# A gated depooling and feed-forward kernel: index work by groups of four batches, context work handed over between engines, and half of the low parts by a product

### Which function is being tuned?

```python
def _hnet_depool(h, h_patch_full, patch_lens):
    bidx = jnp.cumsum(patch_lens, axis=1) - 1
    boundary_mask = boundary_mask.at[jnp.arange(bsz)[:, None], bidx].set(1)
    x = h_patch / dt[..., None]
    a = jnp.exp(dt[:, :, None] * A[None, None, :])
    u = (dt * bcoef)[:, :, None, None] * x4
    _, s = jax.lax.associative_scan(comb, (a_b, u), axis=1)
    plug = jnp.clip(jnp.cumsum(boundary_mask, axis=1) - 1, 0, plen - 1)
    return depool[jnp.arange(bsz)[:, None], plug] + h
...
    h = rmsnorm(embeds, g_res)
    h = jnp.einsum('bld,ed->ble', h, W_in) + b_in
    h_patch = rmsnorm(patch_embeds, g_init)
    return _hnet_depool(h, h_patch, patch_lens)
...
    base = jnp.einsum('bsd,od->bso', x, W) + b
    correction = jnp.einsum('bsr,or->bso', jnp.einsum('bsd,dr->bsr', x, V_r), C)
    return base + correction
...
x = x + jnp.tanh(g_xattn[0]) * _L0_xattn_ref(_layernorm(x, axis=-1), ctx_2048, mask_BxS2_if0, ...)
x = x + jnp.tanh(g_ffn[0]) * _L0_ffn_ref(_layernorm(x, axis=-1), L0_ffn_W, L0_ffn_b, L0_ffn_V_r, L0_ffn_C)
```

### Which lines change?

- The one-hots, the counts and the patch numbers are made for batches 0 to 3 first (`one_hots(0)`, `boundaries(0)`), and for batches 4 to 7 inside the loop. The counts lie in spare columns of the `dp_ps` bank in place of `t2_ps`.
- The context row scaling `u`, which DVE did in one pass over three operands, is now a POOL product with the gain (`gain_ctx`) and an ACT copy with the scale (`scale_ctx`). The low part of `dp` moves from POOL, which read a copy that ACT made, to DVE, which reads PSUM (`dp_low`); the ACT copy is gone. The gate factor goes into the decay matrix on POOL.
- The low part of x1^T of odd halves is no longer a DVE subtraction. TensorE adds the negative identity times the high part to `t2_ps`, and ACT copies the rest (`low2`). Even halves stay on DVE.
- Some instructions ahead of the loop stand in another order, and the transposes of half 0 come before the loop.

```diff
-        count_ps = t2_ps[:].rearrange("p a b -> p (a b)")[:, 0:2 * 4 * LO]
-        total_ps = t2_ps[:, 3, 0:2]
-        mean1_ps, corr_ps, mean2_ps, flag_ps = a_ps[1][:, 0, :], b_ps[0], b_ps[1][:, 0, :], b_ps[0][0:1, 0, 0:1]
+        count_ps, total_ps, flag_ps = dp_ps[:, D:D + 4 * LO], dp_ps[:, D + 128:D + 130], dp_ps[0:1, D + 160:D + 161]
+        mean1_ps, corr_ps, mean2_ps = a_ps[1][:, 0, :], b_ps[0], b_ps[1][:, 0, :]
...
             def load_ctx(b):
-                wait(sp, "u_done", b - 3)
+
+                wait(sp, "ctx_sqd", b - 3)
+                wait(sp, "cg_done", b - 3)
                 sp.dma_start(ctx_sb[:, b % 4, :], ctx[b, 0:P, :]).then_inc(ctx_in[b], 16)
...
-            def dp_parts(b):
+            def scale_ctx(b):
+                if b == 0:
+                    wait(act, "ctx_r", 1)
+                else:
+                    wait(act, "s1_done", ready1(b))
+                wait(act, "cg_done", b + 1)
+
+                wait(act, "dp_mm", b)
+                A.activation(u_sb[:], cg_sb[:, b % 2, :], ACT.Copy, scale=s1[:, b, TPB:TPB + 1]).then_inc(s["u_done"], 1)
+
+            def dp_high(b):
                 wait(act, "dp_mm", b + 1)
 
                 wait(act, "g_done", 2 * b - 2)
-                wait(act, "dpl_done", b)
                 A.copy(dp_hi[:, b % 2, :], dp_ps[:, 0:D]).then_inc(s["dph_done"], 1)
-                A.copy(dp_f[:], dp_ps[:, 0:D]).then_inc(s["dpf_done"], 1)
 
             def high2(i):
                 wait(act, "t2_done", i + 1)
 
                 wait(act, "b_done", i - 1)
                 A.copy(x1t_hi[:, i % 2], t2_ps[:]).then_inc(s["hi2"], 1)
+
+            def low2(i):
+
+                wait(act, "lo2_mm", (i + 1) // 2)
+                A.copy(x1t_lo[:, i % 2], t2_ps[:]).then_inc(s["lo2"], 1)
...
-            act.wait_ge(s["gb_in"], 16)
-            A.mul(gb_sb[:], gb_sb[:], tg[:, 0:1]).then_inc(s["gb_scaled"], 1)
-            act.wait_ge(s["gb_scaled"], 1)
-            A.copy(bias_rows[:], b1_b).then_inc(s["bias_hi"], 1)
             act.wait_ge(s["w1_ready"], 1)
             A.copy(w1_hi[:], w1_f[:]).then_inc(s["w1_hi_ready"], 1)
-            high1(1)
+            act.wait_ge(s["gb_in"], 16)
+            A.activation(bias_rows[:], b1_b, ACT.Copy, scale=tg[:, 0:1]).then_inc(s["bias_hi"], 1)
             act.wait_ge(s["ranks_in"], 16)
             A.mul(c_g[:], c_sb, tg[0:R, 1:2]).then_inc(s["c_gated"], 1)
+            scale_ctx(0)
+            high1(1)
             root1_half(0)
-            dp_parts(0)
+            dp_high(0)
             act.wait_ge(s["second_in"], 16)
             A.mul(w2_s[:], w2_raw, tg[:, 1:2]).then_inc(s["w2_scaled"], 1)
+            A.mul(b2_b, b2_b, tg[:, 1:2]).then_inc(s["b2_scaled"], 1)
             high1(2)
-            A.mul(b2_b, b2_b, tg[:, 1:2]).then_inc(s["b2_scaled"], 1)
             root1_half(1)
-            high1(3)
             scale(1)
+            act.wait_ge(s["ident_made"], 2)
+            A.mul(neg_ident[:], ident[:], -1.0).then_inc(s["neg_made"], 1)
+            high2(0)
+            root2(0)
             ctx_squares(1)
             ctx_root(1)
-            root1(1)
+            high1(3)
             act.wait_ge(s["w2_ready"], 1)
             A.copy(w2_hi[:], w2_f[:]).then_inc(s["w2_hi_ready"], 1)
+            root1(1)
             high1(4)
             scale(2)
+            scale_ctx(1)
...
-                    dp_parts(b + 1)
+                    dp_high(b + 1)
                 if i % 2 == 1 and b + 2 < B:
                     root1(b + 2)
+                if i % 2 == 0 and i <= H:
+                    low2(i - 1)
                 if i + 2 < H:
                     scale(i + 2)
+                if i % 2 == 0 and b + 1 < B:
+                    scale_ctx(b + 1)
...
+            def dp_low(b):
+                wait(dve, "dph_done", b + 1)
+                V.tensor_tensor(dp_lo[:, b % 2, :], dp_ps[:, 0:D], dp_hi[:, b % 2, :].bitcast(F32), ALU.subtract
+                                ).then_inc(s["dpl_done"], 1)
...
+            def one_hots(n):
+
+                for hot, part, width in ((hot_hi, bhi, HI), (hot_lo, blo, LO)):
+                    last = V.tensor_tensor(
+                        hot[:, n],
+                        part[:].rearrange("p (c b) -> p c b", b=B)[:, :, 4 * n:4 * n + 4].unsqueeze(2).to_broadcast([P, PT, width, 4]),
+                        iota_hi[:, 0:width, :].unsqueeze(1).to_broadcast([P, PT, width, 4]), ALU.is_equal)
+                last.then_inc(s["hots"], 1)
+
+            def boundaries(n):
+
+                dve.wait_ge(s["counted"], n + 1)
+                V.scalar_tensor_tensor(out=bound[:, n], in0=count_ps, scalar=1.0, in1=block_mask, op0=ALU.min,
+                                       op1=ALU.mult).then_inc(s["bounds"], 1)
+                dve.wait_ge(s["bounds"], n + 1)
+                V.tensor_reduce(bound_own[:, n], bound[:, n].rearrange("p (b l) -> p l b", b=4), AX.X, ALU.max
+                                ).then_inc(s["own"], 1)
+                dve.wait_ge(s["own"], n + 1)
+                V.tensor_tensor_scan(inrow[:, n], reset_lo[:, 0:LO], bound_own[:, n], 0.0, ALU.mult, ALU.add
+                                     ).then_inc(s["inrow"], 1)
+                dve.wait_ge(s["inrow"], n + 1)
+                V.tensor_tensor(rows_below[:, n], less, inrow[:, n, LO - 1:LO].to_broadcast([P, HI]), ALU.mult)
+                V.tensor_tensor(
+                    own_rows[:, n], same.unsqueeze(1).unsqueeze(3).to_broadcast([P, TPB, HI, LO // TPB]),
+                    inrow[:, n].rearrange("p (a j) -> p j a", j=TPB).unsqueeze(2).to_broadcast([P, TPB, HI, LO // TPB]),
+                    ALU.mult).then_inc(s["expanded"], 1)
+
+            one_hots(0)
             dve.wait_ge(s["w1_mean"], 1)
             for k in range(KB):
                 last = V.tensor_tensor(w1_f[:, k, :], w1_g[:, k, :], mean1_ps, ALU.subtract)
             last.then_inc(s["w1_ready"], 1)
             dve.wait_ge(s["ctx_std"], 1)
             V.reciprocal(s1[:, 0, TPB:TPB + 1], std1[:, 0, TPB:TPB + 1]).then_inc(s["ctx_r"], 1)
-            dve.wait_ge(s["gb_scaled"], 1)
-            scale_ctx(0)
+            dve.wait_ge(s["msk_in"], 16)
+            boundaries(0)
...
+            V.scalar_tensor_tensor(out=bias_rows[P // 2:, :], in0=b1_b[P // 2:, :], scalar=tg[P // 2:, 0:1],
+                                   in1=bias_rows[P // 2:, :].bitcast(F32), op0=ALU.mult, op1=ALU.subtract
+                                   ).then_inc(s["bias_split"], 1)
             sums1(0)
             make_pick(0)
+            dp_low(0)
             recip1_half(0)
...
             dve.sem_inc(s["t_done"], 1)
+            residual(0)
             sums1(1)
-            residual(0)
+            sums2(0)
             recip1_half(1)
             dve.wait_ge(s["w2_scaled"], 1)
             dve.wait_ge(s["w2_corr"], 1)
             V.tensor_tensor(w2_g[:], w2_s[:], corr_ps[:], ALU.add).then_inc(s["w2_gated"], 1)
+            low2(0)
             sums1(2)
-            sums2(0)
             sums1(3)
+            recip2(0)
             dve.wait_ge(s["w2_mean"], 1)
             for k in range(KB):
                 last = V.tensor_tensor(w2_f[:, k, :], w2_g[:, k, :], mean2_ps, ALU.subtract)
             last.then_inc(s["w2_ready"], 1)
             recip1(1)
-            scale_ctx(1)
-            dve.wait_ge(s["totals"], 1)
-            V.tensor_scalar(beyond[:], total_ps, float(P), None, ALU.is_gt).then_inc(s["flag_in"], 1)
-            own_part(1).then_inc(s["expanded"], 1)
-            sums1(4)
             for i in range(1, H + 2):
                 b = i // 2
-                if i <= H:
+                if 1 < i <= H and i % 2 == 1:
                     low2(i - 1)
+                if i == 1:
+                    sums1(4)
                 if i + 4 < H:
                     sums1(i + 4)
                 if i < H:
                     residual(i)
-                if i == 1:
-                    dve.wait_ge(s["flag_mm"], 1)
-                    V.tensor_copy(flag[:], flag_ps).then_inc(s["flag_set"], 1)
-                if i <= H:
+                if 1 < i <= H:
                     recip2(i - 1)
-                if i % 2 == 0 and b + 1 < B:
-                    scale_ctx(b + 1)
+                if i % 2 == 1 and b + 1 < B:
+                    dp_low(b + 1)
                 if i < H:
                     sums2(i)
                 if i % 2 == 1 and b + 1 < B:
...
+                if i == 1:
+                    one_hots(1)
+                if i == 2:
+                    boundaries(1)
...
+            def gain_ctx(b):
+                pool.wait_ge(ctx_in[b], 16)
+
+                wait(pool, "u_done", b - 1)
+                G.tensor_tensor(cg_sb[:, b % 2, :], ctx_sb[:, b % 4, 0:D], ginit_b, ALU.mult).then_inc(s["cg_done"], 1)
...
+            pool.wait_ge(s["con_in"], 16)
+            pool.wait_ge(s["tanh_done"], 1)
+            G.tensor_scalar(con[:, C_DEC:C_Q], con[:, C_DEC:C_Q], tg[:, 0:1], None, ALU.mult
```

(148 more changed lines are left out.)

40 lines of the change are left out of this document (4 added, 36 removed).

### What does the profiler show before the change?

One profiled execution on the slowest core, in us unless ns is written; L12 is line 12 of the kernel. 1 busy time (PEld: TensorE's weight loads), 2 busy tenths in 40 slices (PEclk: granted clock), 3 DMA queues, 4 the chain that ended last, 5 costly groups with the idle time before them and its releaser, 6 DMA issues.

```text
span 94.3 us, 1864 instructions
## 1 busy us (share of the span) xinstructions
PE 81.1 (86%) x598; PEld 71.8 (76%) x598; DVE 80.8 (86%) x170; ACT 53.8 (57%) x139; POOL 72.0 (76%) x69
## 2 busy tenths in 40 slices
PE   4971889973959999999997999899889999899950
PEld 1441777753859799989986998799779999798840
DVE  1489897999989979997999799979997994999960
ACT  0796608677969773965666466746674435313300
POOL 6216563699899999999998989898989975864500
PEclk9999958999999999999999999999999999999998
DMA  1999999999980085049020203020203022021153
GB/s 24 379 368 364 403 402 413 398 413 402 407 327 14 3 335 221 7 83 361 2 111 3 111 0 118 0 111 0 111 7 111 3 111 111 0 111 75 57 203 127
DMA packets 6827, 16.05 MB, mean 170 GB/s; under 512 B 896, under 2 KB 1408, under 8 KB 6816
## 3 DMA queue, kind: packets, MB, share of 16 engines
q1 hardware_dynamic: 6384, 15.44, 43.4%
q10 hardware_dynamic: 432, 0.47, 1.7%
HBM read 11.71 MB, written 4.19 MB: 169 GB/s over the span
## 4 chain that ended last, share of the span: by engine, by line
PE 47%; DVE 36%; issue 9%; POOL 2%; ACT 1%; DVEq 1%
PE a_ps L738 14%; PE b_ps L789 9%; DVE x_sb L430 8%; DVE u_sb L464 7%; PE dp_ps L798 5%; PE g_ps L776 5%; PE t_ps L764 4%; DVE bn L408 4%; DVE x1t_lo L434 3%; DVE pick L472 3%; PE b_ps L728 3%; DVE out_sb L454 3%; PE plug_ps L806 2%; PE plug_ps L807 2%; DVE hot_lo L504 2%
## 5 line engine op out<-in xcount | busy, mean ns | idle before, releaser
L673 POOL TENSOR_TENSOR xt_lo<-in_sb,xt_hi 128x512 fp32r<-128x512 f32 x16 | 21.5, 1346 | 7.4 <-ACT xt_hi L302 7.4
L668 POOL TENSOR_TENSOR out_sb<-x_sb,second_sb 128x512 f32<-128x512 f32 x16 | 21.4, 1336 | 3.0 <-DVE x_sb L430 3.0
L327 ACT CAST x1t_hi<-t_ps 128x512 fp32r<-128x512 f32 x16 | 9.4, 587 | 19.2 <-PE t_ps L764 19.2
L678 POOL TENSOR_TENSOR t_sb<-t_sb,in_sb 128x512 f32<-128x512 f32 x15 | 19.7, 1313 | 0.0
L738 PE MATMUL a_ps<-w_hi,xt_hi 128*128 128x256 f32 x60 | 18.9, 315 | 0.0
L789 PE MATMUL b_ps<-w_hi,x1t_hi 128*128 128x256 f32 x62 | 17.6, 284 | 0.0
L789 PE MATMUL b_ps<-w_lo,x1t_hi 128*128 128x256 f32 x62 | 17.5, 282 | 0.0
L789 PE MATMUL b_ps<-w_hi,x1t_lo 128*128 128x256 f32 x62 | 17.5, 282 | 0.0
L738 PE MATMUL a_ps<-w_lo,xt_hi 128*128 128x256 f32 x60 | 16.9, 281 | 0.0
L738 PE MATMUL a_ps<-w_hi,xt_lo 128*128 128x256 f32 x60 | 16.8, 281 | 0.0
L430 DVE TENSOR_TENSOR x_sb<-g_ps,t_sb 128x512 f32<-128x512 f32 x16 | 11.0, 685 | 5.4 <-PE g_ps L776 5.4
(11 more groups left out here) (117 smaller groups left out, 175.2 us busy)
## 6 DMA issues: line engine op xcount, KB each, us to landing
in_sb<-in_x SPq DMA_DIRECT2D x16, 512.0 KB, 8.6
out_x<-out_sb SPq DMA_DIRECT2D x15, 256.0 KB, 2.0
ctx_sb<-in_ctx SPq DMA_DIRECT2D x8, 256.0 KB, 6.2
second_sb<-in_second SPq DMA_DIRECT2D x1, 384.0 KB, 6.5
first_sb<-in_first ACTq DMA_DIRECT2D x1, 258.0 KB, 2.9
gb_sb<-in_gain_bias SPq DMA_DIRECT2D x1, 256.0 KB, 5.2
out_x<-out_sb SPq DMA_DIRECT2D x2, 128.0 KB, 2.1
con<-in_consts ACTq DMA_DIRECT2D x1, 131.0 KB, 4.3
```

Source lines behind the costliest of these rows:

```text
L327: A.copy(x1t_hi[:, i % 2], t2_ps[:]).then_inc(s["hi2"], 1)
L668: G.tensor_tensor(out_sb[:, i], x1_sb[:, i % 3], b2_b.unsqueeze(1).to_broadcast([P, 2, D]), ALU.add).then_inc(s["x1b_done"], 1)
L673: G.tensor_tensor(xt_lo[:, i % XR], xt_sb[:, i], xt_hi[:, i % XR].bitcast(F32), ALU.subtract).then_inc(s["xt_lo_done"], 1)
L678: G.tensor_tensor(t_sb[:, i % TR], t_sb[:, i % TR], x_sb[:, i], ALU.add).then_inc(s["tx_done"], 1)
```

### How fast was the old version?

| what | value |
|---|---|
| median of 3 runs | 96.73 us (96.29 to 98.09) |
| the profiled execution: its own time, and its span | 96.15 us, 94.3 us |
| mean granted TensorE clock of the profiled execution | 0.977 |
| busy, share of the span: PE, DVE, ACT, POOL | 86%, 86%, 57%, 76% |
| chain that ended last: PE, DVE, issue, POOL, ACT | 47%, 36%, 9%, 2%, 1% |
| PE busy in 10 to 15 us, and the granted clock there | 4.44 us, 0.66 |
| PE busy in 20 to 25 us and in 25 to 30 us | 2.86 us, 4.01 us |

### Faster or slower?

New time over old: 1.139, so slower.

The changed kernel is slower: 111.39 us as the median of 4 runs (109.34 to 112.52), and 1.139 times the kernel before (95% interval 1.110 to 1.169). The medians are of all runs, while these factors compare only the faster runs of each kernel, within 1.5% of its fastest. The granted TensorE clock over the whole span goes with this scatter: it was 0.965 in the 109.34 us run and 0.923 in one of 112.20 us. The profiled execution, the longest of the four, took 112.52 us and has a span of 110.6 us against 94.3 us before.

A forecast was written before the change was run, and what follows sets the result against it. DVE's index work was taken to bound the front, TensorE and DVE in turn the loop. Savings of 3.0 us ahead of the loop and 1.3 in it, less 0.8, gave 3.5 us, so 93.2 us (90.8 to 96.2).

The forecast's parts named there:

- The one-hots halve: Ahead of the loop on DVE: halving the one-hots, 2.9 us together, saves 1.4 us for W1 and all behind it.
- The first pick comes 2.3 us sooner: Ahead of the loop: halved one-hots and the second group out of counting and expanding bring the pick, at 15.18 us, forward.
- The reordered fill gives 0.7 us more: Ahead of the loop: the reordered pipeline fill, half 0 transposed before the loop, may add 0.7 us, making 3.0 us.
- The second group's work in the loop costs 0.8 us with its stall: In the loop: the second group's index work and a TensorE stall on it take back about 0.8 us.
- DVE falls below TensorE: In the loop: DVE falls from 9.5 to about 7.8 us per batch, leaving TensorE's 8.75 us pace; 1.3 us saved.
- The negative product costs 0.24 us a batch: In the loop on TensorE: one added product of 512 columns per batch, 0.24 us, lifts its batch from 8.5 to 8.75 us.
- The way to a slower kernel that was named, at 98.5 us: In-order hand-over waits stop TensorE 0.6 us per batch, front saving only 1 us; slower by over 2%: chance 0.06.

### Why was the prediction wrong?

The prediction was 93.2 us (90.8 to 96.2), 3.5 us faster; the time was 111.4 us. The main cause of the outcome is that TensorE, which does the products in program order, was made to wait at three places for work that comes late, and ran at half clock behind them. In the changed kernel it idles 3.0 us ahead of 12.9 us, 4.0 us ahead of 27.6 us and 3.1 us ahead of 36.8 us, and the granted clock is 0.5, which is 1.2 GHz, from 13.7 to 20.6 us, from 27.4 to 30.8 us and from 37.7 to 41.1 us. Of 16.3 us of lost span, 11.7 are lost by attend 5, the product of x and W1 for half 5. With only the index work of batches 4 to 7 moved back ahead of the loop the kernel took 106.45 us in place of 111.85, with the order of the fill changed as well 102.24 us; with no wait removed and only idle products put into the gaps it took 105.76 us at a clock of 1.0. Of the 15.3 us that the changed kernel takes longer (111.85 less 96.58) moves of instructions took back 9.6 us; the other 5.7 us are explained in part only.

Step by step:

- **The one-hots halve, and all behind them comes 1.4 us sooner: right for W1, wrong beyond.** W1's mean subtraction started at 7.25 instead of 9.01 us, 1.8 us sooner.
- **The first pick comes 2.3 us sooner: it came 0.7 us sooner.** The index work itself did come sooner: `own_rows`, its last step, ended at 11.27 instead of 13.94 us, 2.7 us. But the pick also needs products of TensorE that stand behind the first decay, and that decay waits for the split of the bias rows, which the prediction left out. The change put this split on DVE behind the index work: it ran from 11.30 to 12.67 us where it had run from 10.46 to 10.88 us, and the first decay began at 12.92 us against 13.10 us. The split also took 1.37 us, beside a POOL pass, where it had taken 0.42 us. With the context scaling back on DVE it took 0.48 us, that pass being over, but it stood further back in the queue and ended at 12.85 us, so its place counts, and a short split alone wins nothing. `rows_below`, a step of the index work, did not shrink with its width: 1.20 us beside a POOL pass in both kernels, where the same operation in the loop took 0.19 us. In the changed kernel it ended 0.04 us after a POOL pass that had begun 0.12 us before it.
- **The reordered fill gives 0.7 us more: this is the step that failed worst.** Only the length of the chain ahead of the first pick was costed, not what each in-order queue would meet. The change put the low-weight products of the first attend (x by the low part of W1) behind the first decay, so nothing filled the wait for the bias rows. On DVE it put the low part of half 0, which waits for the early transposes, ahead of the statistics, and W2's mean subtraction and with it the reciprocals of batch 1 began at 24.35 us instead of 20.75 us, partly for that and partly for the half clock ahead of it. On ACT the roots of batch 1 now stand behind the rounding of W2, and u of batch 1 behind those, a rounding of x and the scaling of half 2. So the second decay, the first thing TensorE does in the loop, began at 27.6 us where it had begun at 23.5 us. Forecast for the fill and the index work together: 3.0 us gained. Attend 3 started 5.3 us later (29.93 against 24.64 us). With the low-weight products ahead of the decay again, the reciprocals ahead of W2's mean subtraction and u ahead of W2's rounding, on top of the second group's index work moved, the kernel took 102.24 in place of 106.45 us.
- **The second group's work in the loop costs 0.8 us with its stall: it costs about 5.4 us, all ahead of attend 5.** With that work alone moved ahead of the loop the kernel took 5.4 us less. Its one-hots stand at the end of DVE's first round, and TensorE needs their counts ahead of attend 4. `hot_lo` took 1.50 us beside POOL where it takes 0.42 us alone, TensorE waited 3.1 us, and the half clock lengthened attend 4 from 1.4 to 2.4 us. A later wait, for the second group's boundaries, is 0.7 us. The change also moved into the loop the two steps of a flag that sends far patches another way, and TensorE waits 0.6 us for each: the two batches that hold them, from 44.96 to 64.66 us, took 9.7 and 10.0 us, the following ones 8.95. They took as long with the index work moved ahead of the loop, so these 1.8 us are not the index work's; that they are the flag's is read from the traces, for no run moved the flag.
- **DVE falls below TensorE, and the pace of the loop becomes TensorE's 8.75 us: nearly right.** The batches that carry neither index work nor a step of the flag took 8.95 and 8.96 us, and one 8.75, against 9.3 to 9.5 where DVE had set the pace. With the context work back on DVE and POOL attend 5 to attend 15 took 48.8 instead of 46.4 us, so the hand-over is worth 2.4 us in the loop, up to 0.3 us in a plain batch and 1.8 us in the two with the steps of the flag. The whole kernel took 111.16 us with it, which can't be told from 111.85 us: the hand-over is not what made the kernel slow. With the steps of the flag still on top, attend 5 to attend 15 lost 1.25 us, where 1.3 us had been forecast as gained in the loop.
- **The negative product costs 0.24 us a batch: right in the loop, missed in the tail.** With the odd low parts back on DVE the kernel took 109.61 us, 2.2 us less. 0.9 us of that is in the loop, 0.25 to 0.30 us in each plain batch, and 1.2 us in the tail, where the round from TensorE to ACT, back to TensorE and to ACT again is hidden by nothing.
- **The way to a slower kernel that was named, at 98.5 us: right in its sort, wrong in its place.** It named in-order waits on the hand-overs, 0.6 us in every batch of the loop. The in-order waits were in the fill of the pipeline, 3 to 4 us each, and each had a price in clock that the prediction did not ask for, though the kernel before already shows a clock of 0.64 from 12 to 16 us, behind its own wait for the counts.

The rows of DVE beside POOL agree with the Trainium skill, "SBUF — State Buffer", section "SBUF: two separate sides": it says that DVE and GpSimd share one pair of ports, that a DVE operation with two SBUF inputs and a GpSimd operation that reads SBUF hold it in turn, for a whole instruction, and that the other one blocks. `rows_below`, of 1.20 us beside POOL and 0.19 us alone, is that; no run here took the POOL pass away in that place by itself, and the kernel before has the same 1.20 us, so it is read from the traces and not shown by an experiment. The Trainium skill, "TensorE: Matmul & The Clock Gate", section "What's actually happening", says that the clock is granted at half or at full rate by how busy the array has been; the trace agrees, with 0.50 and 1.00 in every stretch that holds no change between them.

### What carries over to other kernels?

Before instructions are reordered in the fill of a pipeline, walk the queue of the engine that is to be kept busy and write beside each wait the time at which its releaser can be done, through that engine's own queue; the sum of the work on a chain doesn't show such waits. Price a wait of TensorE of some us at more than its length: here three waits of 10 us together cost another 6 us in clock, and idle products in the gaps gave that back with no other change (111.85 to 105.76 us). Index or set-up work that is cheap in an idle fill can be dear in a full loop, where it stalls one engine at the end of another's round, so put it where its engine idles.

### What did the runs show of the hardware?

- The half clock does not follow from one gap alone. Behind the 3.0 us of idling at 10 to 13 us the clock fell at 13.7 us in the changed kernel, but only at 17.9 us, after one more gap, with the second group's index work moved ahead of the loop; with the context work back on its old engines the gap was 2.8 us and the clock did not fall before 25 us; with the order of the fill changed the last gap was only 1.5 us, and the clock fell all the same, at 14.9 us. Runs of one kernel differ in it, 0.908 to 0.965 over the span, and 109.3 to 113.3 us with that. With the gaps filled the four times lie within 0.6 us.
- A DVE operation with two SBUF inputs can take several times its own length beside POOL: 1.20 against 0.19 us for 128x32, 1.50 against 0.42 us for 128x512 in bf16, 1.37 against 0.48 us for 64x256. The POOL pass can be the longer one too: the one beside `own_rows` took 1.81 us, where the same operation takes 1.27 us elsewhere.
